# Graph attention and routed feed-forward: gathered rows as the stationary operand of the mix

**Trace summary.** The page is one execution under the profiler, slowest core; times in us unless marked ns, Lnnn a source line. Parts: engine busy times, 40 slices in busy tenths (PEclk is TensorE's granted clock), DMA queues, the critical chain, the costliest instruction groups (busy, mean ns, idle before and its releaser), DMA issues. The chain is left out here.

```text
span 870.1 us, 10487 instructions
## 1 busy us (share of the span) xinstructions
PE 668.9 (77%) x3209; PEld 322.5 (37%) x3209; DVE 580.5 (67%) x1686; ACT 467.1 (54%) x719; POOL 432.4 (50%) x422
## 2 busy tenths in 40 slices
PE   5667567757780177879997979999639989799896
PEld 2333233323340023334443434444325545354342
DVE  3897885988985636468858698774515489757500
ACT  3777688966890124446756466767526680037300
POOL 2245357778625777777767577574110024541000
PEclk9867888969995587989999999999859998899999
DMA  9999999999965655579998688712258857662000
GB/s 334 398 410 401 336 399 402 412 333 405 393 235 182 216 179 173 182 245 282 290 254 264 204 273 276 249 63 74 85 171 279 291 163 262 229 218 98 1 25 24
DMA packets 82821, 211.22 MB, mean 243 GB/s; under 512 B 13124, under 2 KB 14148, under 8 KB 82760
## 3 DMA queue, kind: packets, MB, share of 16 engines
q1 hardware_dynamic: 59784, 139.60, 43.2%
q0 software_dynamic: 22976, 70.90, 26.7%
HBM read 166.85 MB, written 43.61 MB: 242 GB/s over the span
## 5 line engine op out<-in xcount | busy, mean ns | idle before, releaser
L876 POOL DMA_INDIRECT y_src<-qytab,idx x160 | 164.3, 1027 | 55.0 <-issue 46.6
L456 DVE FIND_INDEX8 raw<-ones,adj_sb 128x8 uint32<-128x1032 f32 x128 | 154.5, 1225 | 0.0
L915 PE MATMUL u_bank<-y_src,diag 128*128 128x512 f32 x320 | 145.1, 600 | 3.9 <-ACT diag L977 3.9
L1070 DVE CUSTOM_DVE_ANT_0 dot_junk<-own_src,y_src,rk 128x512 f32<-128x512 f32 x160 | 110.2, 748 | 53.1 <-DMA y_src<-qytab,idx 51.3
L568 ACT ACTIVATE counted_junk<-adj_sb 128x4096 f16<-128x4096 uint32 x32 | 115.8, 3620 | 14.8 <-DMA adj_sb<-in_adj 14.8
L933 PE MATMUL o_bank<-wv,mix_t 128*128 128x512 f16 x384 | 101.0, 419 | 28.3 <-DVE mix_t L1102 28.3
L699 PE MATMUL ps_q<-m_hl,y_t 128*128 128x512 f16 x384 | 104.1, 411 | 5.4 <-ACT q L585 4.6
L915 PEld LDWEIGHTS u_bank<-y_src,diag 128*128 128x128 f32 x320 | 58.9, 192 | 67.4 <-issue 66.9
L386 POOL TENSOR_SCALAR y<-xg,mv,rstd 128x512 f32<-128x512 f32 x32 | 66.6, 2082 | 29.2 <-DMA qytab<-y 24.7
L1627 POOL DMA_INDIRECT out<-res,tok x32 | 31.3, 978 | 94.9 <-DVE res L1690 91.8
L679 PE MATMUL ps_t<-ident,y_rows 128*128 128x128 f16 x256 | 24.0, 248 | 67.8 <-POOL y_rows L391 67.8
(11 more groups left out here) (339 smaller groups left out, 1237.4 us busy)
## 6 DMA issues: line engine op xcount, KB each, us to landing
adj_sb<-in_adj SPq DMA_DIRECT2D x32, 2048.0 KB, 11.7
xg<-in_x SPq DMA_DIRECT2D x8, 1024.0 KB, 13.3
qytab<-y SPq DMA_DIRECT2D x32, 256.0 KB, 11.3
qytab<-q SPq DMA_DIRECT2D x32, 256.0 KB, 11.3
x1tab<-x SPq DMA_DIRECT2D x32, 256.0 KB, 4.4
y2ttab<-y_t SPq DMA_DIRECT2D x32, 256.0 KB, 3.6
res<-y2ttab SPq DMA_DIRECT2D x8, 1024.0 KB, 5.6
res<-x1tab SPq DMA_DIRECT2D x8, 1024.0 KB, 6.2
```

What stands on the lines that cost most here:

```text
L456: last = dve.max_index(raw[:, t // GROUP % 2, t % GROUP, r * FIRST:(r + 1) * FIRST], ones8[:, :], adj_sb[:, t % ADJ, r, :])
L876: pool.indirect_dma_start(out=y_src[:, c % RING, :], out_offset=None, in_=qy_rows, in_offset=bass.IndirectOffsetOnAxis(ap=idx[:, u, n:n + ...
L915: pe.matmul(u_bank[b][:, :], diag[:, (CHUNK0[u] + n) % DIAGS, :], y_src[:, (CHUNK0[u] + n) % RING, :], start=(n == 0), stop=False, skip_gr ...
L1070: dve.tensor_tensor_reduce(out=dot_junk[:, c % JUNK], in0=own_src[:, u % QR, 0], in1=y_src[:, c % RING], scale=1.0, scalar=rk[:, TILES[u], ...
```

**Starting point.**

| what | before |
|---|---|
| median of 3 runs | 873.18 us (871.83 to 880.41) |
| the profiled execution: its time | 871.88 us |
| the profiled execution: its span | 870.1 us |
| mean granted TensorE clock | 0.893 |
| busy over the span: PE, DVE, ACT, POOL | 668.9, 580.5, 467.1, 432.4 us |
| attention stage: first and last mix matmul start | 301.0, 612.4 us |
| chunk gathers from 312.1 to 561.5 us | 135, mean 1035 ns busy, 39.0 us between them on "issue" |
| PE busy, 320 to 370 us / 520 to 570 us | 40.49 / 50.00 us of 50 |
| granted clock in the same two stretches | 0.85 / 1.00 |
| DMA share in the same two stretches | 0.57 / 0.77 |

**Reference program.**

```python
y = layernorm(x)
q, k, v = y @ W_q.T + b_q, y @ W_k.T + b_k, y @ W_v.T + b_v
z = (q @ k.T) / sqrt(512) * adj
z = where(z == 0, -10000, z)
x = x + relu(softmax(z, axis=1) @ v)
x = x + ffn_light(layernorm(x)) + scatter(routed rows: ffn_heavy(...))
```

**Change tried.** The two operands of the mix change sides: each 128-feature quarter of a gathered chunk is the stationary operand and the diagonal is the moving one, four matmuls for each one of before; the rest's matmul is cut in four likewise. The bank then holds features on partitions. The transposition, its bank and the SBUF copy `mix` are gone; there are three `u_bank`s; the f16 halves are made straight from them. The ring has 43 slots. VectorE makes the low half ahead of a step's dots, where before it did so behind the dots and the residual.

```diff
-RING = 41
+RING = 43
-OWN, MIX, TURN_MIX, VALUES, NORM, TURN_Y2, LEAVE_Y2 = 2, 4, 5, 6, 10, 11, 11
+OWN, MIX, SPLIT_MIX, VALUES, NORM, TURN_Y2, LEAVE_Y2 = 2, 4, 5, 6, 10, 11, 11
-        mix = sb("mix", [P, 2, D], F32)
-        u_bank = [pb(f"u_bank{b}", [P, D], F32) for b in range(2)]
-        t_bank = pb("t_bank", [P, KC, P], F32)
+        u_bank = [pb(f"u_bank{b}", [P, KC, P], F32) for b in range(3)]
 TensorE:
                 def mix_rows(u):
-                    b = u % 2
+                    b = u % 3
...
-                    wait(pe, mix_left, u - 1)
+                    wait(pe, mt_low, u - 2)
                     for n in range(K_OF[u]):
...
-                        pe.matmul(u_bank[b][:, :], diag[:, (CHUNK0[u] + n) % DIAGS, :], y_src[:, (CHUNK0[u] + n) % RING, :],
-                                  start=(n == 0), stop=False, skip_group_check=True)
+                        for k in range(KC):
+                            pe.matmul(u_bank[b][:, k, :], y_src[:, (CHUNK0[u] + n) % RING, k * P:(k + 1) * P],
+                                      diag[:, (CHUNK0[u] + n) % DIAGS, :], start=(n == 0 and k == 0), stop=False, skip_group_check=True)
                     pe.wait_ge(rr_left, u // GROUP + 1)
-                    pe.matmul(u_bank[b][:, :], rr_t[:, u // GROUP % 2, u % GROUP, :], keep["ym"][:, :], start=False, stop=True,
-                              skip_group_check=True).then_inc(mix_done, 1)
-
-                def turn_mix(u):
-                    pe.wait_ge(mix_left, u + 1)
-                    wait(pe, mt_low, u)
                     for k in range(KC):
-                        last = pe.transpose(t_bank[:, k, :], mix[:, u % 2, k * P:(k + 1) * P], ident[:, :])
-                    last.then_inc(mt_full, 1)
+                        last = pe.matmul(u_bank[b][:, k, :], keep["ym"][:, k * P:(k + 1) * P], rr_t[:, u // GROUP % 2, u % GROUP, :],
+                                         start=False, stop=True, skip_group_check=True)
+                    last.then_inc(mix_done, 1)
 ScalarE, first in a step:
-                def leave_mix(u):
-                    act.wait_ge(mix_done, u + 1)
-                    wait(act, mt_full, u - 1)
-                    act.activation(mix[:, u % 2], u_bank[u % 2][:, :], ACT.Copy).then_inc(mix_left, 1)
-
                 def high_mix(u):
-                    act.wait_ge(mt_full, u + 1)
+                    act.wait_ge(mix_done, u + 1)
                     wait(act, o_full, u - 1)
-                    act.activation(mix_t[:, u % 2, :, 0, :], t_bank[:, :, :], ACT.Copy).then_inc(mt_high, 1)
+                    act.activation(mix_t[:, u % 2, :, 0, :], u_bank[u % 3][:, :, :], ACT.Copy).then_inc(mt_high, 1)
 VectorE, in a step:
                         weights((step - MIX) // GROUP)
+                    if at(step, SPLIT_MIX) is not None:
+                        low_mix(step - SPLIT_MIX)
                     if at(step, 0) is not None:
                         dots(step)
...
                         residual(step - VALUES)
-                    if at(step, TURN_MIX) is not None:
-                        low_mix(step - TURN_MIX)
```

More of the change, by code:

```diff
@@ L825, in attend_listed @@
             "dots_done", "soft", "arg_ready", "e_ready", "w_ready", "rr_ready", "rr_full", "rr_left")
-        diag_ready, mix_done, mix_left, mt_full, mt_high, mt_low = sems(
-            "diag_ready", "mix_done", "mix_left", "mt_full", "mt_high", "mt_low")
+        diag_ready, mix_done, mt_high, mt_low = sems("diag_ready", "mix_done", "mt_high", "mt_low")
         o_full, o_left, x1_ready, mean_ready, squared = sems("o_full", "o_left", "x1_ready", "mean_ready", "squared")
@@ L948, in _ @@
                         values(step - VALUES)
-                    if at(step, TURN_MIX) is not None:
-                        turn_mix(step - TURN_MIX)
                     if at(step, TURN_Y2) is not None:
@@ L986, in own_rows, with high_mix @@
                                    scale=rk[:, TILES[u], SIGMA:SIGMA + 1]).then_inc(x_ready, 1)
-                def leave_mix(u):
+                def high_mix(u):
                     act.wait_ge(mix_done, u + 1)
-                    wait(act, mt_full, u - 1)
-                    act.activation(mix[:, u % 2], u_bank[u % 2][:, :], ACT.Copy).then_inc(mix_left, 1)
-                def high_mix(u):
-                    act.wait_ge(mt_full, u + 1)
                     wait(act, o_full, u - 1)
-                    act.activation(mix_t[:, u % 2, :, 0, :], t_bank[:, :, :], ACT.Copy).then_inc(mt_high, 1)
+                    act.activation(mix_t[:, u % 2, :, 0, :], u_bank[u % 3][:, :, :], ACT.Copy).then_inc(mt_high, 1)
                 def leave_values(u):
@@ L1020, in _ @@
                 for step in range(LAST_STEP):
-                    if at(step, TURN_MIX) is not None:
-                        leave_mix(step - TURN_MIX)
+                    if at(step, SPLIT_MIX) is not None:
+                        high_mix(step - SPLIT_MIX)
                     if at(step, MIX) is not None and (step - MIX) % GROUP == 0:
@@ L1028, in _ @@
                         leave_values(step - VALUES)
-                    if at(step, TURN_MIX) is not None:
-                        high_mix(step - TURN_MIX)
                     if at(step, MIX) is not None and (step - MIX) % GROUP == 0:
@@ L1101, in low_mix @@
                     dve.wait_ge(mt_high, u + 1)
-                    dve.tensor_tensor(mix_t[:, u % 2, :, 1, :], t_bank[:, :, :], mix_t[:, u % 2, :, 0, :], ALU.subtract).then_inc(mt_low, 1)
+                    dve.tensor_tensor(mix_t[:, u % 2, :, 1, :], u_bank[u % 3][:, :, :], mix_t[:, u % 2, :, 0, :], ALU.subtract).then_inc(mt_low, 1)
                 def residual(u):
@@ L1164, in _ @@
                         preps.step(dve.tensor_reduce(rt_sum[:, :], rt_row[:, :], AX_X, ALU.add))
-                    if step == TURN_MIX:
+                    if step == SPLIT_MIX:
                         dve.wait_ge(over_sum, 1)
```

**Predicted.** The attention stage was taken to end when GpSimd's gather queue and then TensorE's backlog end. Savings of 9 + 5 + 6 - 4 = 16 us gave 857 us, range 841 to 877.

**Effect.** Slower: a run takes 2.3% more time than it did.

The change makes the kernel slower: 894.37 us median (893.7 to 899.53) against 874.35 us of the kernel before (four runs of each), a ratio of 1.0233 with a 95% interval of 1.0177 to 1.0289. The prediction was 857 us.

What follows compares the result with a forecast made beforehand.

Steps and rivals of the forecast that it cites:

- A step's dots now wait for a mix: Attention stage, VectorE: dots wait up to 14 us for the widest tile's mix, holding back own-row slots; 4 us lost.
- the nearly level engines: Attention stage: GpSimd, issuing gathers until 561.5 us, and TensorE, full from about 505 us, were taken as nearly level.
- all the gains that were summed: Attention stage: 9 us from the turn, 5 us from TensorE's low-half waits, 6 us from GpSimd's slot waits.
- TensorE's waits for the low half mostly go: Attention stage: of TensorE's 22.1 us of waits for VectorE's low half, most go; counted as 5 us gained.
- GpSimd's 20 us of slot waits shrink: Attention stage: GpSimd's waits for ring and own-row slots shrink with quicker TensorE and two more slots, perhaps by 6 us.
- The turn (the transposition of the mix) leaves TensorE: Attention stage, TensorE: 0.43 us a tile saved, 14 us over 32 tiles; about 20 tiles count, 9 us gained.
- The mix costs the same: TensorE's mix: eight 128-column instructions with own weight loads take 0.87 us a chunk, against 0.9 us before.
- The strongest way to the other side: TensorE's mix: unhidden weight loads cost 140 us more, perhaps 40 absorbed, about 960 us; slower by over 1% had chance 0.16.
- the bad case: TensorE's mix: weight loads not hidden behind 128 columns, 0.109 + 0.109 us an instruction, 1.74 us a chunk.

**Why the prediction was wrong.**

It said 857 us, faster; the measured time is 894.37 us against 874.35 us. The main cause is VectorE's new order: its low half of the mix (the weighted sum of gathered rows that TensorE makes) stands ahead of a step's dots. With the low half alone put back behind the residual, and all else as changed, the kernel took 876.53 us against 877.39 us (ratio 0.9991); with that order alone put into the kernel before, it took 932.06 us (1.0625).

How it costs. VectorE has 31 to 32 us of work in each group of four tiles, and a group lasted 36 to 43 us in the kernel before: it was never the busiest engine, but in the short groups nearly so. Its dots need only gathered rows, which were there (no wait for a gather in 394 to 576 us), so before they filled the time in which TensorE was in a mix. Behind the low half they wait for that mix: VectorE stood 12.2 us idle behind a 16-chunk mix, with six dots, 4 us of work, ready. The dots, the softmax of the next group, the residual, and through ScalarE the squares and normed rows came late, and TensorE then waited 52.4 us for the softmax rest, the normed rows and the diagonals in 320 to 620 us, against 5.2 us before. Four groups took 180.6 us instead of 157.5 us. On queues, the Trainium skill says on the page "TensorE: Matmul & The Clock Gate", section "Architectural detail: the array is 16× 32×32, not 1× 128×128", that ScalarE and VectorE take their queues strictly in order, while TensorE can pull weight loads ahead. The trace agrees: none of the ready dots passed the waiting low half in those 12.2 us.

The steps of the prediction:

- *"A step's dots now wait for a mix, up to 14 us for the widest tile, which can hold back own-row slots: 4 us given back."* This is the step that failed. The wait was seen rightly (12.2 us, 13.1 at the longest), but it was priced only where it holds GpSimd's slots; VectorE was left out of the nearly level engines. The path is VectorE to ScalarE and to TensorE. The price is not 4 us but about 20: the changed kernel took 894.37 us, the one with the order put back 876.53 us (ratios to the kernel before 1.0233 and 0.9991), as much as all the gains that were summed (20 us).
- *TensorE's waits for the low half mostly go, 5 us.* They went, from 22.1 us to 1.2 us. But here the wait that was taken from TensorE by putting the low half ahead of the dots came back at what the dots feed; and with the order put back the waits for the low half were 26.7 us again.
- *GpSimd's 20 us of slot waits shrink by 6 us.* They grew to 48.0 us, and the last gather started at 585.7 us, not 561.5 us. Rows were in time nevertheless: no dot waited for one in 394 to 576 us.
- *The turn (the transposition of the mix) leaves TensorE, 9 us of it where TensorE is full.* It left, 0.43 us a tile. With the order put back no gain can be measured (0.9991). Part went into the mix, below; where TensorE was full at the full clock a group was 0.7 us shorter (35.64 us against 36.38). In the profiles the groups with a 16-chunk tile were 1 to 2 us longer, with TensorE waiting for VectorE and then at a lower granted clock (0.92 against 1.00 in one of them, where the 16-chunk mix took 16.16 us, not 13.97 us). This last part rests on one profile each and lies within the spread of runs, so where the rest of the gain went stays open.
- *The mix costs the same, 0.87 us a chunk.* Nearly: from the start of a five-chunk mix to the next work it took 4.57 us, 0.914 us a chunk, against 4.39 us, 0.878 us a chunk, before; that is some 6 us over 160 chunks (0.036 x 160).
- *The strongest way to the other side: weight loads that do not hide behind 128 columns, 960 us.* It did not happen: five chunks are 40 instructions, 0.114 us each, where the bad case had a load and its columns one behind the other, 0.109 + 0.109 us; they overlap almost wholly. The Trainium skill, page "TensorE: Matmul & The Clock Gate", section "LDWEIGHTS (loading the stationary operand)", has a load's time go by its columns, which gives an estimate of 106.7 ns for 128. The trace agrees: 32 loads, each with a matmul of one column, took 3.48 us, 0.109 us each. The kernel was slower by another road.

What stays open is how the loss divides among the steps of a group of four. Putting the low half back only in the step of a group's last dots returned half (ratio 1.0116); only in the widest tile's step, almost nothing (1.0200); ScalarE's high half one place earlier alone, little (1.0171); the last two together 1.0122, about their sum. No single step carries it.

**What to carry to other kernels.**

Before a producer is put ahead of other work in an in-order queue, ask what that other work feeds and whether it has its inputs already: work that is ready belongs in front of work that waits for another engine. An engine with 31 us of work in a 36 us period has, by that count, 5 us to spare, whatever its share of the whole span says. And price a removed wait only together with the wait that the new order makes; here the trace of the kernel before held both waits, the 22.1 us that TensorE waited for the low half and the 14 us mix that VectorE would stand behind.

**What the runs showed of the hardware that was not expected.**

In these traces TensorE got less clock behind waits, and narrow matmuls paid for it as wide ones did. TensorE of the changed kernel, two mixes of a tile of two chunks: the first behind busy TensorE, the second behind waits.

```profile
458.63 1.95 PE L913 MATMUL u_bank<-diag,y_src 128*128 128x128 f32 x16
...
474.21 1.12 PE L936 MATMUL y_bank<-ident,y 128*128 128x128 f32 x4 [4.14 <-ACT y L998]
475.78 3.76 PE L913 MATMUL u_bank<-diag,y_src 128*128 128x128 f32 x16 [0.45 <-ACT diag L968]
```

The same 16 instructions took 3.76 us, at a granted clock of 0.50, after TensorE had been idle 4.14 us, and 1.95 us, at 1.00, behind busy TensorE: the lower and the higher of its two levels (1.2 and 2.4 GHz). Wide ones in the kernel before: twelve matmuls of 512 columns took 4.45 us at a clock of 0.62 behind 3.69 us of idle time, and 2.76 us at 1.00. Over the four groups TensorE was busy 154.8 us instead of 145.3 us, at a granted clock of 0.86 to 0.96 instead of 0.96 to 1.00. It had no more work to do than before: at the full clock a group's work with the exchanged operands took 34.98 us (in the kernel with the low half put back), before the change 35.87 us. So these 9.5 of the 23.1 us come with the lower clock, on top of the waits themselves.
